# Ternary weights: rounding by an int16 write on GpSimd and one int16 clip on VectorE, instead of an added constant, ScalarE signs and two-pass VectorE clips

## What was changed

GpSimd now multiplies by the reciprocal of gamma and writes int16 into the memory of the final weights (`w_int` is `w` seen as int16); the conversion to int16 rounds. VectorE turns each piece into -1, 0 or 1 in one pass, from int16 to float16 in place. ScalarE takes no part, and its four sign operations are gone; VectorE clips all eight pieces with one operation each. In the lead stage the clips stand at steps 29, 31, 49 and 56 (piece 1 at 31, which was 30). The loads of C into `cb` wait for the rounding of the piece that lay there, no longer for its sign. TensorE waits for one counter of finished pieces.

```diff
-        round0=27, ..., sign0=29, sign1=30, sign2=49, sign3=56, ...
+        round0=27, ..., sign0=29, sign1=31, sign2=49, sign3=56, ...
...
         w = sb("w", [P, WP, F], F16)
+        w_int = w[:, :, :].bitcast(I16)
...
         def round_weights(pool, k, values):
-            nc.gpsimd.tensor_scalar(values, values, inv_gam[:, k // CG:k // CG + 1], ROUNDER, ALU.mult, ALU.add).then_inc(rounded, 1)
-
-        def signs_on_act(act, k, values):
-
-            act.wait_ge(rounded, k + 1)
-            nc.scalar.activation(w[:, k], values, ACT.Sign, bias=minus_rounder[:, :]).then_inc(tern_act, 1)
-
-        def signs_on_dve(dve, k, values):
+            nc.gpsimd.tensor_scalar(w_int[:, k], values, inv_gam[:, k // CG:k // CG + 1], None, ALU.mult).then_inc(rounded, 1)
+
+        def clip_weights(dve, k):
 
             dve.wait_ge(rounded, k + 1)
-            nc.vector.tensor_scalar(w[:, k], values, ROUNDER, 1.0, ALU.subtract, ALU.min).then_inc(clipped, 1)
-            dve.wait_ge(clipped, SIGN_BY_DVE.index(k) + 1)
-            nc.vector.tensor_scalar(w[:, k], w[:, k], -1.0, None, ALU.max).then_inc(tern_dve, 1)
+            nc.vector.tensor_scalar(w[:, k], w_int[:, k], 1.0, -1.0, ALU.min, ALU.max).then_inc(ternary, 1)
...
                 for g in range(CG):
-                    sp.wait_ge(*tern_of[g])
+                    sp.wait_ge(rounded, g + 1)
                     rows = c_dram[g * (NS // CG):(g + 1) * (NS // CG), :]
...
-                    for j in range(CG):
-                        if j in SIGN_BY_ACT and i == AT[f"sign{j}"]:
-                            signs_on_act(act, j, raw[j])
...
-                act.wait_ge(step_done, STEPS + RUNS)
-                signs_on_act(act, CG, raw[CG])
                 gelu(1, 3)
...
                     hi_h(0, k)
-                    if k == 1:
-                        signs_on_act(act, CG + 2, raw[CG + 2])
...
                     for j in range(CG):
-                        if j in SIGN_BY_DVE and i == AT[f"sign{j}"]:
-                            signs_on_dve(dve, j, raw[j])
+                        if i == AT[f"sign{j}"]:
+                            clip_weights(dve, j)
...
                 low_x(3)
-                signs_on_dve(dve, CG + 1, raw[CG + 1])
+                clip_weights(dve, CG)
+                clip_weights(dve, CG + 1)
                 quantise_h(1)
                 low_h(0, 0)
                 low_h(0, 1)
-                signs_on_dve(dve, CG + 3, raw[CG + 3])
+                clip_weights(dve, CG + 2)
+                clip_weights(dve, CG + 3)
```

More of the change, by code:

```diff
@@ L10 @@
 F16 = mybir.dt.float16
+I16 = mybir.dt.int16
 P = 128
@@ L16 @@
 QB = 128.0
-ROUNDER = 1.5 * 2.0 ** 23
 def build(nc, x_own, x_lead, wx_t, wdt_t, b_dt, a_log, d_param, w_pieces, out):
@@ L94, in build @@
     ABS_BY_DVE = (0,)
-    SIGN_BY_DVE = (1, 3, 5, 7)
     ABS_AT = (0, SPLIT // 2, SPLIT - 2, SPLIT)
@@ L106, in build @@
         act_dc=14, act_bt=18, act_z0=24, act_e0=27, act_z1=31, act_e1=31, act_ln=35, act_dut0=61, act_dut1=61, abs3=1,
-        round0=27, round1=28, round2=46, round3=63, sign0=29, sign1=30, sign2=49, sign3=56, corr0=32, corr1=34, du0=48,
+        round0=27, round1=28, round2=46, round3=63, sign0=29, sign1=31, sign2=49, sign3=56, corr0=32, corr1=34, du0=48,
         du1=52, ln0=38, ln1=46,
@@ L141, in build @@
         inv_f = sb("inv_f", [P, 1])
-        minus_rounder = sb("minus_rounder", [P, 1])
         w = sb("w", [P, WP, F], F16)
+        w_int = w[:, :, :].bitcast(I16)
         wsum = sb("wsum", [P, WP])
@@ L239, in build @@
         rounded = sem("rounded")
-        clipped = sem("clipped")
-        tern_dve = sem("tern_dve")
-        tern_act = sem("tern_act")
+        ternary = sem("ternary")
         skip_dg_ready = sem("skip_dg_ready")
@@ L279, in build @@
         ABS_BY_ACT = [k for k in range(CG) if k not in ABS_BY_DVE]
-        SIGN_BY_ACT = [k for k in range(WP) if k not in SIGN_BY_DVE]
-        tern_of = [(tern_dve, SIGN_BY_DVE.index(k) + 1) if k in SIGN_BY_DVE else (tern_act, SIGN_BY_ACT.index(k) + 1)
-                   for k in range(WP)]
         PROD_BY_POOL = [r for r in range(RUNS) if r not in PROD_BY_DVE]
@@ L447, in _ @@
                 nc.gpsimd.memset(inv_f[:, :], 1.0 / F).then_inc(const_ready, 1)
-                nc.gpsimd.memset(minus_rounder[:, :], -ROUNDER).then_inc(const_ready, 1)
                 nc.gpsimd.memset(dsum[:, :, 0:1], 0.0).then_inc(const_ready, 1)
-                pool.wait_ge(const_ready, 6)
+                pool.wait_ge(const_ready, 5)
                 def skip_diagonal():
@@ L1007, in z @@
                         if k == 0:
-                            for j in range(ND):
-                                pe.wait_ge(*tern_of[j])
+                            pe.wait_ge(ternary, ND)
                     if k == 0:
@@ L1052, in project @@
                     if i == 0:
-                        pe.wait_ge(*tern_of[CG + k])
+                        pe.wait_ge(ternary, CG + k + 1)
                     if k == 0 and i == 1:
@@ L1197, in _ @@
                 magnitudes(ABS_BY_DVE[0])
-                dve.wait_ge(const_ready, 6)
+                dve.wait_ge(const_ready, 5)
                 dve.wait_ge(id_ready, 2)
```

## The program it belongs to

```python
def ternarize_weights(w):
    gamma = jnp.mean(jnp.abs(w))
    return jnp.sign(jnp.round(w / (gamma + EPS))) * gamma

def bitlinear(x, w):
    xn = layer_norm(x)
    x_hat = absmax_quant(xn)
    w_hat = ternarize_weights(w)
    return jnp.einsum('bsd,od->bso', x_hat, w_hat)

x = x + _L0_attn_ref(_layernorm(x), W_xproj, W_dt, b_dt, A_log, D_param)   # the scan
x = x + _L0_ffn_ref(_layernorm(x), w_fc, w_proj)                           # bitlinear, gelu, bitlinear
```

## Baseline

| | before |
|---|---|
| median of 3 runs | 255.91 us (255.62 to 255.92) |
| the profiled execution: time, span of its slowest core | 255.99 us, 254.2 us |
| TensorE busy | 228.4 us, 90% |
| VectorE busy | 215.9 us, 85% |
| ScalarE busy | 195.6 us, 77% |
| GpSimd busy | 169.7 us, 67% |
| chain that ended last, largest shares | TensorE L1065 10%, TensorE L1017 3%, VectorE L1332 2% |

### Profiler output for the unedited kernel

How to read it: one execution, slowest core, us unless ns; L and a number is a source line. 1 busy time by engine, 2 the same in 40 slices (tenths; PEclk the granted TensorE clock), 3 DMA queues, 4 the chain that set the end, 5 groups by cost and what they waited for, 6 DMA issues and landing times. The chain is left out here.

```text
span 254.2 us, 4597 instructions; the slowest of 8 cores (252.8 to 254.2 us)
## 1 busy us (share of the span) xinstructions
PE 228.4 (90%) x1600; PEld 178.9 (70%) x1600; DVE 215.9 (85%) x361; ACT 195.6 (77%) x315; POOL 169.7 (67%) x190
## 2 busy tenths in 40 slices
PE   5689879999779986999999989988999988999995
PEld 5538778888669975889897977866754435555574
DVE  2679987878999798999999999999998899879431
ACT  2149699899998999999978969979338899875210
POOL 3332989998699806898999998987368881041000
PEclk9999999999999998899999999999999999999999
DMA  6899500001910469910000000000000000001111
GB/s 158 255 308 315 180 3 3 6 0 39 248 48 3 165 166 295 309 59 0 3 3 0 3 0 3 0 0 1 4 0 0 3 0 1 0 3 41 41 42 43
DMA packets 4672, 17.47 MB, mean 69 GB/s; under 512 B 1237, under 2 KB 1493, under 8 KB 2986
## 3 DMA queue, kind: packets, MB, share of 16 engines
q1 hardware_dynamic: 4650, 17.18, 22.8%
HBM read 16.09 MB, written 1.09 MB: 68 GB/s over the span
## 5 line engine op out<-in xcount | busy, mean ns | idle before, releaser
L544 POOL TENSOR_TENSOR pp<-hh,cb 128x512 f32<-128x512 f32 (+1 forms) x62 | 73.4, 1215 | 19.5 <-DVE hh L1277 18.4
L653 ACT ACTIVATE w<-delta,neg_a 128x512 f32<-128x512 f32 x64 | 45.1, 717 | 6.3 <-DVE hh L1277 6.3
L932 PE MATMUL y<-ident,pp 128*128 128x128 f32 x256 | 42.6, 285 | 6.7 <-POOL pp L544 3.8
L1277 DVE TENSOR_TENSOR_SCAN hh<-w,hst,aux 128x512 f32<-128x512 f32 (+1 forms) x40 | 42.8, 1100 | 1.4 <-PE aux L902 0.8
L932 PEld LDWEIGHTS y<-ident,pp 128*128 128x128 f32 x256 | 28.9, 144 | 15.7 <-POOL pp L544 11.3
L1277 DVE TENSOR_TENSOR_SCAN hh<-w,hst,dbu 128x512 f32<-128x512 f32 (+1 forms) x32 | 37.0, 1194 | 1.3 <-PE dbu L910 0.8
L902 PE MATMUL dbu<-bs,dut 128*128 128x128 f32 x256 | 32.1, 277 | 2.3 <-DVE w L1251 2.2
L673 ACT ACTIVATE bs<-dut,bt 128x512 f32<-128x512 f32 x48 | 34.0, 715 | 0.0
L902 PEld LDWEIGHTS dbu<-bs,dut 128*128 128x128 f32 x256 | 30.5, 192 | 4.9 <-issue 3.8
L653 ACT ACTIVATE w<-dsum,neg_a 128x512 f32<-128x512 f32 x48 | 31.7, 710 | 0.0
L1017 PE MATMUL y<-w,delta 128*128 128x512 f16 x128 | 29.4, 379 | 1.5 <-DVE delta L1338 1.5
(11 more groups left out here) (184 smaller groups left out, 462.7 us busy)
## 6 DMA issues: line engine op xcount, KB each, us to landing
cb<-in_w_pieces SPq DMA_DIRECT2D x4, 1024.0 KB, 9.2
cb<-c_dram SPq DMA_DIRECT2D x4, 1024.0 KB, 6.5
xl<-in_x_lead SPq DMA_DIRECT2D x4, 256.0 KB, 4.4
xo<-in_x_own SPq DMA_DIRECT2D x2, 512.0 KB, 9.5
hh<-b_dram SPq DMA_DIRECT2D x1, 1024.0 KB, 7.8
work_lead<-in_w_pieces SPq DMA_DIRECT2D x1, 1024.0 KB, 8.1
dsum<-in_w_pieces SPq DMA_DIRECT2D x1, 1024.0 KB, 10.5
xl<-in_w_pieces SPq DMA_DIRECT2D x1, 1024.0 KB, 13.4
```

The lines of the kernel that those rows point to most:

```text
L544: nc.gpsimd.tensor_tensor(pp[:, r % 4, lo:hi], hh[:, r % 4, lo:hi], cb[:, n // per, n % per * CH + lo:n % per * CH + hi], ALU.mult).then_i ...
L653: nc.scalar.activation(da[:, g % DA], source, ACT.Exp, scale=neg_a[:, a, n:n + 1]).then_inc(exp_ready, 1)
L932: i = nc.tensor.matmul(y[:, t, a * P:(a + 1) * P], pp[:, r % 4, t * P:(t + 1) * P], ident[:, :], is_transpose=True, start=(s == 0), stop=( ...
L1277: nc.vector.tensor_tensor_scan(hh[:, r % 4, lo:hi], da[:, (STEPS + s) % DA, lo:hi], fill[bank_of(fill_of_own[r])][:, lo:hi], hst[:, s:s + ...
```

## Expected

It took VectorE and TensorE to pace the lead stage, ScalarE nearly full, VectorE the own scan, and TensorE nearly continuous in the feed-forward. Savings of 1.5 + 0.4 + 0.5 = 2.4 us gave 253.5 us, range 251.8 to 256.0.

## Measured

Run time went up by 11.2%.

The kernel after took 284.57 to 289.66 us (median 288.74 us, 4 runs) against 255.83 us (255.62 to 255.92, 4 runs) before: a ratio of 1.112, 95% interval 1.109 to 1.115. It is clearly slower. The rows of before are of the same core.

What follows compares the result with a forecast made beforehand.

Steps and rivals of the forecast that it cites:

- The sum: Whole kernel: savings of 1.5 us (lead stage), 0.4 us (handover) and 0.5 us (feed-forward), together 2.4 us, giving 253.5 us.
- the strongest way to end slower: Lead stage and feed-forward: GpSimd's int16 write takes half as long again as 1.97 us, giving 257.0 us; chance of slower 0.09.
- GpSimd's second correction: Lead stage: GpSimd waited 2.49 us for VectorE before this correction; it and the chain behind move up about 2 us.
- GpSimd's roundings beside VectorE's scaling of the hidden values: Feed-forward: these roundings stay beside VectorE's scaling; no term in the sum.
- four such clips: Lead stage: VectorE takes 4 x 0.69 = 2.8 us of clips, gives up 4.2 us, so saves 1.4 us.
- 1.5 us there: Lead stage's end: gain counted from VectorE saving 1.4 us, ScalarE 4.0 us and GpSimd's chain moving up about 2 us.
- 0.4 us at the handover: Handover: TensorE waits 0.64 us once for ScalarE's scaled B; with ScalarE ahead, 0.4 us is gained.
- The 0.5 us of the feed-forward's gap: Feed-forward: TensorE's 0.69 us gap waits behind VectorE's clips; two 0.69 us clips replace 1.90 us, saving 0.5 us.
- the own half's scan passes on what it is handed: Own half's scan: VectorE, busy 60.93 of 63 us, sets the pace with unchanged work, so earlier gains pass through.

## Looking back

### Why the prediction was wrong

**The main cause.** The forecast was 253.5 us, a little faster; the kernel took 284.6 us, 11.2% more than before. The cause is GpSimd's write of an integer: it takes 5.44 us for a piece of 128x2048, where the float write took 1.97 us. With a float write put back and the rest of the change kept, but for the clip's lower bound, which was left out, the kernel took 258.65 us. With int32 in place of int16 the write took 5.44 us as well, with float16 1.97 us, and the kernel with the float16 write, which clips at both bounds, took 265.02 us: it is the write of an integer, not its width, that costs. The integer writes only multiply, where the float writes multiply and add; a float write that only multiplies was not run.

**The step that failed first.** The sum had no term for GpSimd at all; it took over the time of its float write. The forecast did name a longer integer write as the strongest way to end slower, but priced it at half as long again (about 3 us) and the kernel at 257.0 us. It was 2.76 times as long. Nor did that price add up: 1 us more for each of six pieces is 6 us on 253.5, not 257.0, and what takes up the rest was not said. No row of the kernel before showed a write of an integer by GpSimd, so the term rested on nothing, and its range should have been much wider.

**What the longer write did, in the lead stage.** Here the loss is 12.3 us by the first scan of the own half; with the change made for the first four pieces alone the kernel took 268.19 us beside 256.35. GpSimd has no idle time from 52 to 97 us, so VectorE waits 3.96 us for the fourth piece (0.49 before). Beside GpSimd's writes, and the late work behind them, VectorE is held: the clip of the first piece took 4.71 us and two other one-source operations 2.31 and 2.23 us, each instead of 0.69, and an addition of two SBUF tensors 3.40 instead of 1.22 us. These five losses (3.5, 4.0, 1.6, 1.5 and 2.2) make 12.8 us. That is read from the trace, and they overlap with other waits; no run took them away one by one, so how the 12.3 us split between VectorE held, GpSimd late and TensorE's lower granted clock (0.76 from 66 to 80 us, 1.00 before) is not tested. The forecast had GpSimd's second correction, which had waited 2.49 us for VectorE, move up by about 2 us; it started 4.8 us later (70.36 instead of 65.55 us), behind the two long writes.

**What it did in the feed-forward.** The forecast said that GpSimd's roundings beside VectorE's scaling of the hidden values "stay". They did not stay as they were: the scaling, which was held before as well, is held until the write ends, so the hold grew with the write. Two halves that took 4.77 us before took 11.75 us, and TensorE stood still for 9.43 us behind them. With the bound of four such scalings taken from PSUM, so that VectorE reads one operand from SBUF and one from PSUM, and the integer writes left as they were, the kernel took 270.53 us: 13.2 of the 14.9 us that the feed-forward had lost came back, a part of it from holds that the kernel before had too.

The Trainium skill says, in "GPSIMD Engine Reference", section "8. Key points", that GpSimd shares its SBUF interfaces with VectorE and contends with VectorE instructions in a 2-port perf mode or with two SBUF inputs. The trace agrees: the scaling of 128x512, a fast form (0.49 us alone, where a reduction of the same size takes 0.68), took 4.93 and 5.63 us, done 0.3 us behind the end of GpSimd's write each time, and 0.75 us with a PSUM operand in a slower form of the instruction. An addition of two SBUF tensors took 3.40 us instead of 1.22, while statistics over 512 columns of one SBUF tensor took 0.69 us inside a write, as they do without one.

**VectorE's clip.** The clip was estimated at 0.69 us, as an operation with two bytes on both sides; it took 0.68 to 0.69 us wherever nothing held it. "VectorE: DVE Perf Modes" of the Trainium skill, section "Side-by-side: where the cycles go for N=2048 bf16", has about 693 ns for 2,048 bf16 elements in the 4x mode; the trace agrees, with int16 and float16 in their place. But the forecast added four such clips to 2.8 us in the lead stage, where they took 7.4 us (4.71 + 0.93 + 1.07 + 0.69). Quick writes do not cure that: with float16 writes of 1.97 us and two short passes for each piece, the eight passes of that stage took 10.7 us instead of 5.5, as six of them end 0.55 us behind the end of GpSimd's other work, and the kernel took 265.02 us.

**ScalarE's freed time.** The forecast counted on ScalarE, nearly full in the lead stage, and on 1.5 us there and 0.4 us at the handover. With the float write put back and ScalarE still free of signs, ScalarE was busy 3.8 us less in that stage, and the own scan still began 2.1 us later than before: ScalarE's time was not what the stage waited for there, and VectorE, which took over the clips, was busy 2.7 us more. In that run a clip took at least 1.22 us, not 0.69, and up to 2.99; a kernel with both the quick write and a single short pass was not run, so what this step would be worth there stays open.

**The small terms.** The 0.5 us of the feed-forward's gap could not show under a pause of 9.43 us. That the own half's scan passes on what it is handed held nearly: of 12.3 us it gave back 0.8.

### What to carry to other kernels

An output type is part of an instruction's price: when a diff changes it, look for a row with that type, and if there is none, let the range say so. Before giving GpSimd a longer instruction, list the VectorE operations that will run beside it and look in a trace for which of them are held; here `tensor_scalar` on whole SBUF tiles and an addition of two SBUF tensors waited for the end of GpSimd's instruction, while statistics, reductions and an operation with a PSUM operand ran on. An engine that is nearly full need not be the one that paces a stage; take work from it only onto an engine that has time.

### What the runs showed of the hardware

- GpSimd's `tensor_scalar` on 128x2048 from float32: 1.97 us to float32 or float16 (multiply and add), 5.44 us to int16 or int32 (multiply alone).
- A VectorE `tensor_scalar` held by GpSimd waits to the end of the instruction: scalings of 0.49 us took 4.93 and 5.63 us beside writes of 5.45 and 5.44 us, and two halves of 0.75 us took 11.75 us beside two writes of 11.3 us together. GpSimd can lose too: a write that began at 77.87 us beside a VectorE addition of two SBUF tensors took 6.40 us instead of 5.44.
- A VectorE `scalar_tensor_tensor` with one operand in PSUM is not held: 0.75 us for 128x512 and 1.28 us for 128x1024 inside a write. Nor are `BATCH_NORM_STATS2` (0.69 us for 128x512) and `TENSOR_REDUCE` (1.2 us for 128x1024), which read one SBUF tensor.
- After a pause of 9.43 us TensorE's next eight matmuls took 3.60 us instead of 1.90, at a granted clock of 0.50, the lower of its two levels; in the window from 66 to 80 us, where it waited for fills to be used, the granted clock was 0.76.
